# Attention of an audio tower on 8 cores: the first transfers of SyncE's queue in another order

## The chip, the cores and the metric
The kernel runs on the 8 cores of one Trainium2 chip. Each core normalises and attends to its own 8 of 64 sequences; there is no traffic between cores, but all share the chip's memory. The time is device microseconds of the slowest core. Before the change it is 341.03 us (median of 3 runs, 340.62 to 342.34).

## The reference, cut to what matters
The input `x` is (64, 256, 128). A 5-tap convolution with batch normalisation and ReLU gives `h` (64, 252, 128). Then

```python
q = (x @ Wq + bq).reshape(B, T, Hh, d)          # x: layer norm of h, 8 heads, d = 16
k, v, p = ...                                   # p: projected position embeddings, P = 511 rows
matrix_bd = rel_shift(q_v @ p.T)[:, :, :, :T] * scale
scores = (q_u @ k.T) * scale + matrix_bd
attn = softmax(scores)
out = (attn @ v) @ Wo + bo
```

and `h + out` goes through a last normalisation that is added to it. `rel_shift` skews each row of a score matrix by its own index; the kernel does that skew by writing the raw position scores to a scratch tensor in DRAM with one pitch and reading them back with another.

## The kernel before, in words
The first 157 us compute the batch statistics of all 64 sequences and the core's own convolution; the next few project queries and keys. The change is in the third block, `attend_block`.

A head's scores of the core's 8 sequences are made in two *halves* (queries 0 to 125 and 126 to 251). The halves run in the order head 0, head 1 (first query half), head 0, head 1 (second), then head 2, head 3 (*pair 1*) and so on: 16 halves. A half has 4 *steps* of 2 sequences each, so there are 64 steps, n = 0 to 63. A step is: position scores added on VectorE (L1332, `x_neg<-s_p,bd`), exponentials on ScalarE (L1266), division by the sum on GpSimd (L1105), transposition on TensorE (L1182) and a copy of it (L991), then the product with the values on TensorE (L1200, `o_p<-e_t,v_sb`), four steps behind the scores (L1153, `s_p<-k_stack,q_rows`).

The raw position scores come in 128 groups q (L1126, `raw_p<-p_stack,q_stack`), 8 for a half. Groups 0 to 23 are made ahead of step 0, and then each step makes two more, right behind its own score products: step n makes groups 24 + 2n and 25 + 2n, so step 4 makes group 32, the first of head 2. Four groups make one *chunk* c of `raw_sb`, two chunks a half.

All transfers of this block are issued by SyncE (SP), in one written order:
- `store_raw(c)` (L1035): chunk c to the scratch tensor, 544 KB. It waits until the four groups have been copied out of PSUM.
- `load_bd(half, part)` (L1047): the skewed half back from the scratch tensor, two transfers of 504 KB. It waits for the landing of both stores of that half. Step 4·half needs part 0, step 4·half + 2 part 1.
- `load_keys(head)` and `load_queries(head)` (L123, three transfers of 128 KB each): keys of heads 0 and 1 and queries of each head of the later pairs into `k_stack` and `q_stack`. Those of heads 0 and 1 for the queries were issued in the block before.

Three waits on TensorE and VectorE hang on these transfers:

```python
            def raw(q):            # L1113
                if g == 0:         # first group of a head: 0, 8, 32, 40, ...
                    pe.wait_ge(q_loaded[pair % Q_SLOTS][side], 16 * len(QUERY_SLOTS) * (pair // Q_SLOTS + 1))
            def scores(n):         # L1140
                if pair == 0 and a == 0 and n % HALF_STEPS == 0:
                    pe.wait_ge(k_loaded[0][side], 16 * len(KEY_SLOTS))      # n = 0 and n = 4
            def add_positions(n):  # L1323, n even
                    dve.wait_ge(bd_loaded[half % BUFFERS][n % HALF_STEPS // 2], 16 * (half // BUFFERS + 1))
```

GpSimd also waits for the queries of both heads of a pair before it reorders them for the scores (L1088); for pair 1 that is asked behind step 4.

Of the kernel before, what the change touches and what calls it, by code (L numbers as in the profile page):

```python
# [27 lines left out]
def wait(engine, semaphore, value):  # L28

    if value > 0:  # L30
        engine.wait_ge(semaphore, value)


def dram(ap, offset, pattern):
    return bass.AP(tensor=ap.tensor, offset=offset, ap=pattern)
# [80 lines left out]
def load_stack(sp, s, stack, parts, which, slots, head, loaded, only=None):  # L116

    pair, side = divmod(head, 2)
    place = pair % stack.shape[1]
    for slot, part in enumerate(slots):  # L120
        row = STACK * side + slot
        if only in (None, part):
            sp.dma_start(stack[row:STACK * (side + 1):STEP, place, :, :].rearrange("p x y -> p (x y)").bitcast(F32),  # L123
                         parts[head:PARTS:s.H, which, part, :].bitcast(F32)).then_inc(loaded[place][side], 16)
# [739 lines left out]
def attend_block(nc, s, movers, ident, eps, wv_sb, bv_rows, wo_sb, bo_rows, xn_t, parts, v_sb, p_stack, q_stack, k_stack, q_loaded,  # L864
# [26 lines left out]
    with ExitStack() as ctx:  # L891
# [59 lines left out]
        def half_of(m):  # L951
            pair, rest = divmod(m, 4)
            return 2 * pair + rest % 2, rest // 2
# [12 lines left out]
        def store_output(engine, f):  # L966
            a, batches = quarter(f)
            for first, end in OUT_ROWS[a]:
                engine.dma_start(dram(out, (batches.start * s.T + a * s.TT + first) * s.D,
                                      [[s.D, end - first], [s.T * s.D, 4], [1, s.D]]),  # L970
                                 h_tiles[first:end, a, batches, :])\
                  .then_inc(out_stored, 16)
# [4 lines left out]
        def wait_copied(engine, groups):  # L977
            wait(engine, raw_by_act, groups - by_dve(groups))
            wait(engine, raw_by_dve, by_dve(groups))
# [48 lines left out]
        @block.sync  # L1028
        def _(sp):
            def store_raw(c):  # L1030
                wait_copied(sp, s.CHUNK * (c + 1))
                half, i = divmod(c, CHUNKS)
                head, a = half_of(half)
                i += CHUNKS * a
                sp.dma_start(dram(scratch, head * scratch.shape[1] + s.CHUNK * i * s.group_step(),  # L1035
                                  [[s.PITCH, s.WROWS], [s.group_step(), s.CHUNK], [1, s.STORED]]),
                             raw_sb[:, c % RAW_SLOTS, :, :]).then_inc(raw_stored[c % RAW_SLOTS], 16)

            def load_bd(half, part):
                head, a = half_of(half)  # L1040
                for c in range(CHUNKS * half, CHUNKS * (half + 1)):
                    sp.wait_ge(raw_stored[c % RAW_SLOTS], 16 * (c // RAW_SLOTS + 1))

                wait(sp, s_summed, 2 * HALF_STEPS * (half - 3))
                query = s.B * s.PITCH - 1
                first, end = s.B // 2 * part, s.B // 2 * (part + 1)
                sp.dma_start(bd[:, half % BUFFERS, first:end, :],  # L1047
                             dram(scratch, head * scratch.shape[1] + s.TT * a * query + s.WIN - 1 + first * s.PITCH,
                                  [[query, s.TT], [s.PITCH, s.B // 2], [1, s.T]]))\
                  .then_inc(bd_loaded[half % BUFFERS][part], 16)  # L1050

            def load_queries(head):
                wait(sp, raw_ready, 2 * s.GROUPS * (head // 2 - Q_SLOTS + 1))
                wait(sp, q_turned, s.PAIRS * (head // 2 - Q_SLOTS + 1))
                load_stack(sp, s, q_stack, parts, QUERIES, QUERY_SLOTS, head, q_loaded)

            def load_keys(head):
                load_stack(sp, s, k_stack, parts, KEYS, KEY_SLOTS, head, k_loaded)


            for c in range(CHUNKS * HALVES):
                store_raw(c)
                half, late = divmod(c, CHUNKS)
                if c == CHUNKS - 1:
                    load_keys(0)
                if half >= 1 and late == 0:
                    load_bd(half - 1, 0)
                    load_bd(half - 1, 1)
                    if half == 1:
                        load_keys(1)  # L1070
                elif half >= 1:
                    pair, rest = divmod(half, 4)
                    if rest in (1, 2) and 2 * pair + rest + 1 < s.H:
                        load_queries(2 * pair + rest + 1)
            load_bd(HALVES - 1, 0)
            load_bd(HALVES - 1, 1)
            for f, done, count in ((0, out_by_dve, 4), (1, out_by_act, 4), (LAST, out_by_dve, 8)):
                sp.wait_ge(done, count)
                store_output(sp, f)
            sp.wait_ge(out_stored, 16 * 2 * (len(OUT_ROWS[0]) + len(OUT_ROWS[1])))  # L1080
# [31 lines left out]
        def _(pe):  # L1112
# [74 lines left out]
            def values(n):  # L1187

                head, _, batches = step(n)
                wait_weights(pe, n)  # L1190
                wait(pe, o_copied, n // 2)
                if n == 0:
                    pe.wait_ge(v_copied, 4 * s.PAIRS)
                rows = slice(2 * s.DK * (head // 2), 2 * s.DK * (head // 2 + 1))
                cols = slice(s.DK * (head % 2), s.DK * (head % 2 + 2))
                for i, b in enumerate(batches):
                    place = s.TT * (2 * (n % 2) + i)
                    for j in range(2):
                        c = s.TP * j + s.TT * i
                        last = nc.tensor.matmul(o_p[rows, place:place + s.TT], v_sb[:, b, j, head // 2, cols],  # L1200
                                                e_t[:, n % 2, c:c + s.TT], start=(j == 0), stop=(j == 1))
                last.then_inc(o_ready, 1)
# [251 lines left out]
```

## Time and profile before

| what | value |
|---|---|
| median of 3 runs | 341.03 us |
| the profiled execution | 340.45 us |
| its span on the slowest core (core 7) | 338.6 us, so 1.85 us lie around the span |
| spans of the other cores | 332.1 to 338.1 us |
| TensorE busy | 304.8 us (90%) |
| transfers on SyncE's queue | 51.12 MB, 51.1% of the 16 DMA engines' span |

The page shows one execution on the slowest core. Its time slices are an 8.5 us stretch each; the attention begins in slice 19 (at about 161 us). The rows further down come from the trace of the same execution, of core 7 unless a group names another core. A row of SyncE tells when the issuing instruction began and how long it ran, and not when the data landed; the landing is read from the chain of waits, from a row of transfers (median us from issue to landing), or from the instruction that waited for it.

### The profile page before, as it was taken

The page shows a single profiled execution, that of the slowest core. Times are in us where ns is not written, and L with a number is a line of the kernel's source. Part 1 is how long each engine was busy: PE and PEld are TensorE (multiplying, and loading weights), DVE is VectorE, ACT ScalarE, POOL GpSimd, SP SyncE. Part 2 cuts the span into 40 slices and gives each one's busy share as a digit, 9 for nine tenths or more (in the row PEclk, how much of TensorE's full clock was granted, in tenths as well). Part 3 has the DMA queues.
Part 4 walks back from the last instruction along what each step waited for, and adds up shares of the span by engine and source line. Part 5 has one row for each costly group of instructions (what it writes and reads, how often), then busy time and mean ns, then how long its engine had stood idle before and what let it go on. Part 6 is the DMA issues. An engine that isn't in the chain of part 4 may idle for free.

```text
span 338.6 us, 5695 instructions; the slowest of 8 cores (332.1 to 338.6 us)
## 1 busy us (share of the span) xinstructions
PE 304.8 (90%) x1787; PEld 233.8 (69%) x1787; DVE 216.0 (64%) x590; ACT 169.0 (50%) x478; POOL 153.6 (45%) x133
## 2 busy tenths in 40 slices
PE   1699999999999999478899999999999999999980
PEld 1588788788888887443775676777677776666770
DVE  0496999295545003388344777878788888875655
ACT  3315361403030002468339867888688877544562
POOL 1466503594993000340733484449443954444310
PEclk9999999999999999659655999999999999999996
DMA  7945014504011000001788988997899988863013
GB/s 183 235 132 200 0 29 167 194 20 176 0 47 48 3 1 2 2 0 60 220 228 242 289 242 257 298 283 242 258 277 302 275 251 252 260 189 124 1 40 84
DMA packets 44043, 51.74 MB, mean 153 GB/s; under 512 B 3959, under 2 KB 42198, under 8 KB 42894
## 3 DMA queue, kind: packets, MB, share of 16 engines
q1 hardware_dynamic: 43490, 51.12, 51.1%
q10 hardware_dynamic: 524, 0.25, 0.3%
q8 instruction: 15, 0.25, 0.3%
q14 instruction: 14, 0.11, 0.1%
HBM read 27.76 MB, written 18.86 MB: 138 GB/s over the span
## 4 chain that ended last, share of the span: by engine, by line
PE 29%; DMA 16%; ACT 6%; DVE 5%; issue 2%; SPq 1%; DVEq 0%; ACTq 0%
PE o_p L1200 12%; DMA scratch_scores<-raw_sb 9%; DMA bd<-scratch_scores 6%; PE e_p L1182 6%; PE s_p L1153 4%; PE o_p L1169 2%; ACT e_sb L1266 2%; PE raw_p L1135 1%; ACT parts L805 1%; PE raw_p L1219 1%; PE raw_p L1212 1%; ACT raw_sb L1252 1%; DVE y L1349 1%; DMA q_stack<-parts 1%; PE raw_p L1126 1%
## 5 line engine op out<-in xcount | busy, mean ns | idle before, releaser
L1105 POOL TENSOR_TENSOR e_sb<-e_sb,inverse 128x504 f32<-128x504 f32 x64 | 66.0, 1035 | 68.5 <-DVE inverse L1321 67.2
L385 PE MATMUL gram_p<-x_parts 128*128 128x512 f32 x336 | 83.2, 356 | 0.0
L1266 ACT ACTIVATE e_sb<-x_neg,neg_max 128x252 f32<-128x252 f32 x128 | 63.5, 499 | 29.8 <-DVE neg_max L1332 26.9
L1200 PE MATMUL o_p<-e_t,v_sb 128*32 128x128 f32 x512 | 67.5, 275 | 3.9 <-DVE y L1349 2.9
L385 PEld LDWEIGHTS gram_p<-x_parts 128*128 128x128 f32 x336 | 62.9, 188 | 11.0 <-issue 0.9
L318 POOL TENSOR_TENSOR x_raw<-x_raw,m_rows 128x3200 f32<-128x3200 f32 (+2 forms) x6 | 43.8, 7306 | 43.8 <-DMA x_raw<-in_x_rest 33.2
L1200 PEld LDWEIGHTS o_p<-e_t,v_sb 128*32 128x32 f32 x512 | 50.8, 109 | 14.8 <-issue 9.0
L1332 DVE CUSTOM_DVE_ANT_0 x_neg<-s_p,bd 128x252 f32<-128x252 f32 x128 | 48.2, 414 | 18.5 <-DMA bd<-scratch_scores 11.7
L388 PE MATMUL gram_p<-x_parts 128*128 128x512 f32 x112 | 44.3, 395 | 0.0
L1182 PE MATMUL e_p<-ident,e_sb 128*128 128x128 f32 x256 | 42.2, 288 | 0.5 <-POOL e_sb L1105 0.5
L1252 ACT ACTIVATE raw_sb<-raw_p 128x272 f32<-128x272 f32 x112 | 37.8, 387 | 9.6 <-PE raw_p L1126 9.2
L991 DVE COPY e_t<-e_p 128x512 f32<-128x512 f32 x56 | 38.3, 684 | 5.6 <-PE o_p L1200 3.6
L562 DVE TENSOR_TENSOR x_parts<-x_raw,x_parts 128x3200 fp32r<-128x3200 f32 (+2 forms) x6 | 25.2, 4204 | 19.1 <-ACT x_parts L490 19.1
L1126 PE MATMUL raw_p<-p_stack,q_stack 64*128 64x272 f32 x116 | 33.2, 368 | 2.9 <-PEq L676 2.0
L1182 PEld LDWEIGHTS e_p<-ident,e_sb 128*128 128x128 f32 x256 | 28.4, 143 | 10.6 <-issue 2.8
L1153 PE MATMUL s_p<-k_stack,q_rows 64*128 64x256 f32 x128 | 33.3, 344 | 0.5 <-ACT raw_sb L1252 0.5
L490 ACT ACTIVATE x_parts<-x_raw 128x3200 fp32r<-128x3200 f32 (+2 forms) x6 | 15.8, 2626 | 35.3 <-PE gram_p L388 25.7
L1153 PEld LDWEIGHTS s_p<-k_stack,q_rows 64*128 64x128 f32 x128 | 20.1, 196 | 15.1 <-issue 9.3
L555 DVE TENSOR_REDUCE sums<-x_raw 128x128 f32<-128x2688 f32 (+2 forms) x6 | 26.9, 4483 | 0.0
L1090 POOL CAST q_rows<-q_stack 128x512 fp32r<-128x512 f32 x16 | 18.2, 1151 | 15.9 <-DMA q_stack<-parts 13.8
L1266 ACT ACTIVATION_READ_ACCUMULATOR e_sb<-x_neg,neg_max 128x1 f32 x128 | 24.3, 190 | 0.0
L388 PEld LDWEIGHTS gram_p<-x_parts 128*128 128x128 f32 x112 | 21.0, 187 | 4.7
(178 smaller groups left out, 348.6 us busy)
## 6 DMA issues: line engine op xcount, KB each, us to landing
scratch_scores<-raw_sb SPq DMA_DIRECT2D x32, 544.0 KB, 7.8
bd<-scratch_scores SPq DMA_DIRECT2D x32, 504.0 KB, 5.7
x_raw<-in_x_rest SPq DMA_DIRECT2D x4, 1600.0 KB, 8.3
q_stack<-parts SPq DMA_DIRECT2D x24, 128.0 KB, 6.6
x_raw<-in_x_rest SPq DMA_DIRECT2D x1, 1536.0 KB, 10.3
x_in<-in_x_own SPq DMA_DIRECT2D x2, 512.0 KB, 9.1
x_raw<-in_x_rest SPq DMA_DIRECT2D x1, 768.0 KB, 7.6
p_stack<-pos_parts SPq DMA_DIRECT2D x24, 32.0 KB, 1.8
```

What stands on the lines that cost most here:

```text
L318: nc.gpsimd.tensor_tensor(data, data, m_rows[:, :].unsqueeze(1).to_broadcast([PARTS, SIZES[i] + HALO, s.D]), ALU.subtract).then_inc(centre ...
L385: nc.tensor.matmul(gram_p[bank][:, 0:2 * lags * s.D], high, data[:, t + lag:t + lag + lags, :, :].rearrange("p t a c -> p (t a c)"), start ...
L388: last = nc.tensor.matmul(gram_p[3][:, :], low, data[:, t + 1:t + s.CONTEXT, HIGH, :], start=first, stop=end)
L991: op(e_t[:, n % 2, :], e_p[n % 2][:, :]).then_inc(done, 1)
L1105: nc.gpsimd.tensor_tensor(data, data, inverse[:, n % E_SLOTS, :].unsqueeze(2).to_broadcast([s.TT, 2, s.T]), ALU.mult).then_inc(normed, 1)
L1126: nc.tensor.matmul(raw_bank(q)[0:s.WROWS, 0:s.STORED], queries, p_stack[rows, pair, window:window + s.STORED], start=True, stop=True)\
L1153: last = nc.tensor.matmul(s_p[n % 2][0:s.TT, s.TP * i:s.TP * (i + 1)], q_rows[rows, pair % Q_ROWS, b, s.TT * a:s.TT * (a + 1)], k_stack[ro ...
L1182: last = nc.tensor.matmul(e_p[n % 2][:, c:c + s.TT], e_sb[:, n % E_SLOTS, i, PARTS * j:PARTS * (j + 1)], ident[0:s.TT, 0:s.TT], start=True ...
L1200: last = nc.tensor.matmul(o_p[rows, place:place + s.TT], v_sb[:, b, j, head // 2, cols], e_t[:, n % 2, c:c + s.TT], start=(j == 0), stop=( ...
L1252: nc.scalar.activation(raw_sb[:, c % RAW_SLOTS, q % s.CHUNK, :], raw_bank(q)[0:s.WROWS, 0:s.STORED], ACT.Copy)\
L1266: nc.scalar.activation(e_sb[:, n % E_SLOTS, a, 0:s.T], x_neg[:, n % 2, a, :], ACT.Exp, scale=-1.0, bias=neg_max[:, n % 2, a:a + 1], accum_ ...
L1332: nc.vector.tensor_tensor_reduce(x_neg[:, n % 2, i, :], s_p[n % 2][0:s.TT, s.TP * i:s.TP * i + s.T], bd[:, half % BUFFERS, b, :], scale=-1 ...
```

## The change
Only the loop over the chunks on SyncE is changed, and only for chunks 2 to 5. No transfer is added or taken out, and no engine's own order but SyncE's is touched.

```diff
             for c in range(CHUNKS * HALVES):
-                store_raw(c)
+                if c != 5:
+                    store_raw(c)
                 half, late = divmod(c, CHUNKS)
                 if c == CHUNKS - 1:
                     load_keys(0)
                 if half >= 1 and late == 0:
+                    if half == 2:
+                        store_raw(c + 1)
                     load_bd(half - 1, 0)
                     load_bd(half - 1, 1)
+                elif half >= 1:
+                    pair, rest = divmod(half, 4)
                     if half == 1:
                         load_keys(1)
-                elif half >= 1:
-                    pair, rest = divmod(half, 4)
-                    if rest in (1, 2) and 2 * pair + rest + 1 < s.H:
+                    if half == 2:
+                        load_queries(2)
+                    if rest in (1, 2) and 2 * pair + rest + 1 < s.H and half != 1:
                         load_queries(2 * pair + rest + 1)
```

SyncE's queue in the attention, before the change, from the store of chunk 2 to the loads of half 2. `raw_sb` rows are stores, `bd` rows skewed loads; the two `q_stack` rows are the queries of head 2 and of head 3.

```order
L1035 DMA scratch_scores<-raw_sb 128x4x272 [waits raw_by_dve,raw_by_act]
L1047 DMA bd<-scratch_scores 128x4x252 [waits raw_stored1,raw_stored0] x2
L123 DMA k_stack<-parts 16x2048 x3
L1035 DMA scratch_scores<-raw_sb 128x4x272 [waits raw_by_dve,raw_by_act]
L123 DMA q_stack<-parts 16x2048 x3
L1035 DMA scratch_scores<-raw_sb 128x4x272 [waits raw_by_dve,raw_by_act]
L1047 DMA bd<-scratch_scores 128x4x252 [waits raw_stored3,raw_stored2] x2
L1035 DMA scratch_scores<-raw_sb 128x4x272 [waits raw_by_dve,raw_by_act]
L123 DMA q_stack<-parts 16x2048 x3
L1035 DMA scratch_scores<-raw_sb 128x4x272 [waits raw_by_dve,raw_by_act]
L1047 DMA bd<-scratch_scores 128x4x252 [waits raw_stored5,raw_stored4] x2
```

The same stretch of SyncE's queue after the change:

```order
L1035 DMA scratch_scores<-raw_sb 128x4x272 [waits raw_by_dve,raw_by_act]
L1047 DMA bd<-scratch_scores 128x4x252 [waits raw_stored1,raw_stored0] x2
L1035 DMA scratch_scores<-raw_sb 128x4x272 [waits raw_by_dve,raw_by_act]
L123 DMA k_stack<-parts 16x2048 x3
L1035 DMA scratch_scores<-raw_sb 128x4x272 [waits raw_by_dve,raw_by_act] x2
L1047 DMA bd<-scratch_scores 128x4x252 [waits raw_stored3,raw_stored2] x2
L123 DMA q_stack<-parts 16x2048 x6
L1035 DMA scratch_scores<-raw_sb 128x4x272 [waits raw_by_dve,raw_by_act]
L1047 DMA bd<-scratch_scores 128x4x252 [waits raw_stored5,raw_stored4] x2
```

The store of chunk 3 now stands ahead of head 1's keys, the store of chunk 5 ahead of the second skewed load, and the queries of head 2 have moved from ahead of the store of chunk 4 to behind the second skewed load, where those of head 3 follow at once.

## Rows read from the trace of the kernel before
**Rows 1.** page of core 7: granted clock and DMA share in 40 slices

```profile
PEclk9999999999999999659655999999999999999996
...
DMA  7945014504011000001788988997899988863013
```

**Rows 2.** cores: span and mean granted clock

```profile
core 2: 338.1 us, clock 0.932
...
core 7: 338.6 us, clock 0.937
```

**Rows 3.** chain that ended last, core 7: start us, us, what

```profile
173.20 7.80 DMA scratch_scores<-raw_sb
...
181.06 5.82 DMA bd<-scratch_scores
```

**Rows 4.** SyncE's issues in order of time, core 7: start us, us, instruction

```profile
170.21 2.89 SPq L123 DMA_DIRECT2D k_stack<-parts  x3
...
173.20 0.51 SPq L1035 DMA_DIRECT2D scratch_scores<-raw_sb  x1
...
173.76 3.04 SPq L123 DMA_DIRECT2D q_stack<-parts  x3
...
176.89 0.83 SPq L1035 DMA_DIRECT2D scratch_scores<-raw_sb  x1
...
181.06 1.67 SPq L1047 DMA_DIRECT2D bd<-scratch_scores  x2
...
182.82 0.46 SPq L1035 DMA_DIRECT2D scratch_scores<-raw_sb  x1
...
191.50 0.92 SPq L1047 DMA_DIRECT2D bd<-scratch_scores  x2
```

**Rows 5.** load issued 181.52 (core 7), 185.38 (core 2): last, us to landing

```profile
bd<-scratch_scores SPq DMA_DIRECT2D x1, 504.0 KB, 7.1
...
bd<-scratch_scores SPq DMA_DIRECT2D x1, 504.0 KB, 5.8
```

**Rows 6.** TensorE, core 2, then core 7: raw product of group 32

```profile
187.94 0.59 PE L1126 MATMUL raw_p<-p_stack,q_stack 64*128 64x272 f32 x1
...
184.04 0.59 PE L1126 MATMUL raw_p<-p_stack,q_stack 64*128 64x272 f32 x1
```

**Rows 7.** VectorE, core 7: the first step with the second skewed load

```profile
187.04 0.42 DVE L1332 CUSTOM_DVE_ANT_0 x_neg<-s_p,bd 128x252 f32<-128x252 f32 x1 [2.20 <-DMA bd<-scratch_scores]
```

**Rows 8.** TensorE, values of step 0 and step 48: cores 2, 4, 7

```profile
191.38 0.84 PE L1200 MATMUL o_p<-e_t,v_sb 128*32 128x128 f32 x6
...
293.62 1.06 PE L1200 MATMUL o_p<-e_t,v_sb 128*32 128x128 f32 x8
...
185.91 1.06 PE L1200 MATMUL o_p<-e_t,v_sb 128*32 128x128 f32 x8
...
287.69 1.06 PE L1200 MATMUL o_p<-e_t,v_sb 128*32 128x128 f32 x8
...
187.67 1.06 PE L1200 MATMUL o_p<-e_t,v_sb 128*32 128x128 f32 x8
...
293.84 1.03 PE L1200 MATMUL o_p<-e_t,v_sb 128*32 128x128 f32 x8 [0.57 <-DVE y L1349]
```

**Rows 9.** stretches, core 7, last core 2: busy of engines, PEclk, DMA share, GB/s

```profile
165.00:175.00 10.00, 10.00 (x40) 8.34 (x38) 4.14 (x16) 2.85 (x8) 7.01 (x5) 0.50 0.88 230
...
183.00:187.00 4.00, 4.00 (x19) 2.75 (x18) 0.69 (x1) 2.54 (x9) 1.02 (x1) 0.56 0.76 192
...
187.00:190.00 3.00, 3.00 (x22) 2.17 (x20) 2.96 (x13) 2.43 (x9) 1.72 (x2) 1.00 1.17 333
...
177.00:188.00 11.00, 9.85 (x38) 6.93 (x37) 5.03 (x25) 7.85 (x26) 3.09 (x3) 0.50 0.98 272
```

**Rows 10.** TensorE, core 1, at half clock: group 32, and values of step 0

```profile
184.43 0.59 PE L1126 MATMUL raw_p<-p_stack,q_stack 64*128 64x272 f32 x1
...
188.97 0.64 PE L1200 MATMUL o_p<-e_t,v_sb 128*32 128x128 f32 x2
```


## The prediction
> **What bounds the kernel now.** I read the page first, then the cores, then the chain of waits, and last the first 30 us of the attention instruction by instruction. The page [rows 1], in slices of 8.5 us, shows TensorE at full clock except in two stretches before 190 us, and the DMA engines busy nine tenths and more from slice 19 on. The list of cores [rows 2] shows that the time is a maximum over near equals: core 7 ends at 338.6, core 2 at 338.1.
>
> The chain of core 7 passes through the transfers that this change moves: store of chunk 3 from 173.20, 7.8 us, then the second skewed load from 181.06, 5.8 us [rows 3]; the first step that needs that load waits 2.20 us for it [rows 7]. So there is something to win. But core 2 has no such loss. What separates them shows in the stretch from the values of step 0 to those of step 48 [rows 8]: 106.2 us on core 7 (187.67 to 293.84), 102.2 on core 2 (191.38 to 293.62), and 101.8 on core 4 (185.91 to 287.69). I take core 4's 101.8 as the time that TensorE's own work needs there. Core 7 loses 4.4 us to late transfers in it, core 2 only 0.4. Core 2 is late because it started the attention late, and it is bound by TensorE's own row of work.
>
> **What is moved, and what it costs.** In the old queue [rows 4] SyncE issues head 1's keys at 170.21, store 3 at 173.20, head 2's queries from 173.76 to 176.80, store 4 at 176.89, the second skewed load at 181.06 and store 5 at 182.82.
>
> *Store 3 ahead of the keys.* It no longer stands behind three issues of 2.89 us together. Behind the first skewed load SyncE is free at 170.21 [rows 4], so I put the store at 170.5 to 171, if its groups are copied by then. It has 384 KB less ahead of it, but the DMA engines are already backed up: a transfer takes 7 to 8 us here from issue to landing [rows 3, 5]. I expect it to land 1 to 2 us earlier, near 179.5, and the second skewed load to be issued then. The keys are issued 0.7 us later and land near 181; step 4's scores ask for them at 184.0. That costs nothing, and would cost if they came 3 us later still.
>
> *Store 5 ahead of the second skewed load.* Store 5 now precedes that load in the queue and the queries do not: 544 KB more and 384 KB less ahead of it. With issue 1.5 us earlier the load lands 0 to 1.5 us earlier than 187.0. In exchange half 2's load can follow early, since both of its stores are on their way.
>
> *Head 2's queries behind the second skewed load.* This is the term that decides. Group 32 is the first of head 2, stands inside step 4, between its two score products, and waits for those queries on TensorE. Before, it runs at 184.04 on core 7 and at 187.94 on core 2, with no wait beside it [rows 6]. After the change the queries are issued behind both halves of the second skewed load, so not before 181, and what has to move first is everything up to that load. Their landing is worked out from the landing of the load's second transfer before the change: 181.52 + 7.1 = 188.6 on core 7, 185.38 + 5.8 = 191.2 on core 2 [rows 5]. The queries were already ahead of it there, so moving them behind it adds nothing to the sum of bytes; store 5 does: 544 KB, 557 kB, at 333 GB/s (the rate of 187 to 190 us [rows 9]) is 1.7 us. From that goes what the engines idled before: DMA share 0.76 over 183 to 187 us on core 7 is 1.0 us; core 2 has 0.98 over 177 to 188, so I credit it 0.6 only, for the earlier start of store 3 [rows 9]. The queries land at 188.6 + 1.7 - 1.0 = 189.3 on core 7 and at 191.2 + 1.7 - 0.6 = 192.3 on core 2. TensorE stands 5.3 us on core 7 (189.3 less 184.0) and 4.4 us on core 2 (192.3 less 187.9). Everything behind stands with it: the second score product of step 4, so the step's addition on VectorE, so exponentials, copies of raw groups and GpSimd. Bounds of this stall: 2 us, if the engines serve as at their best stretch and the load's read latency is hidden, and 7 us, if the six query transfers slow each other.
>
> The Trainium skill (DMA: Bandwidth & Descriptors, Queues, rings and completion order) says that descriptors are consumed in ring order but that completion is not first in, first out per issuing engine. If the queries overtook a whole load they would land nearly 2 us earlier; no row here shows an overtaking of that size, and it is part of rival B.
>
> *Resuming.* From group 32 to the values of step 0 core 7 needs 3.6 us (184.04 to 187.67 [rows 6, 8]), with the clock rising on the way; core 1, whose clock stayed at 1.2 GHz, needs 4.5 us (184.43 to 188.97 [rows 10]). After a stand of some 5 us the clock should come back later than it did, and I take 4.0. The values of step 0 then begin at 192.3 + 4.0 = 196.3 on core 2, 4.9 us later than 191.4, and at 193.3 on core 7, 5.6 later.
>
> On the clock: TensorE is busy 10.00 of 10 us from 165 to 175 and still at 0.50 [rows 9], so being busy does not by itself bring the 2.4 GHz here. The Trainium skill (TensorE: Matmul & The Clock Gate, What's actually happening) says that "the default state is throttled, and activity releases the throttle". By that the clock would be back soon after the queries land, which is rival A; by the row it need not be.
>
> *What the stand absorbs.* Later transfers were late for TensorE; when TensorE is later, they are not. That gives back up to 4.4 us on core 7 and 0.4 on core 2. The sum is 5.6 - 4.4 = +1.2 us on core 7 (338.6 to 339.8) and 4.9 - 0.4 = +4.5 us on core 2 (338.1 to 342.6). The end is core 2's. With the 1.85 us around the span the execution takes 344.4. The profiled execution before is 340.45, 0.6 under the median of the runs; I leave that out, since another core may be the late one in other runs. Forecast 344.4 us, own range 342.9 to 346.2.
>
> **The rivals.** "No change" is what lies within 0.5%, 1.7 us, of 341.03, about what a measurement of this kernel can tell: 339.3 to 342.7.
>
> A, the clock comes back at once. TensorE resumes in about 2.6 us (4.5 divided by 1.7; an estimate from the half speed stretch and from the share of it that waits on nothing but TensorE) and not 4.0. Core 2 ends at 338.1 + 4.5 - 1.4 = 341.2, the execution at 343.0. For it: the clock rose within the stretch in which step 4 ran on core 7 [rows 9]. Against: 10 busy us at half clock.
>
> B, the stand is short, under 2.5 us, because the queries overtake or because memory is less loaded when the stores go in a block. Core 2 ends near 339.8, the execution at 341.6: no change. For it: the engines idle 1.0 us of 183 to 187 on core 7. Against: the load on core 2's engines.
>
> C, faster: the chain of stores and skewed loads is the bound, and the change starts it earlier. If TensorE did not stand, core 7 would win its 4.4 us, and core 2 its 0.4: the maximum would be 337.7, the execution 339.5 or, where core 7's kind of loss makes the slowest core, a bit less. Place: the 2.20 us wait of VectorE [rows 7] and its kind in the later halves. It decides only if head 2's queries land before 184 on core 7, which asks for under 3 us from their issue where such transfers take 6 to 8 us.
>
> D, worse: the stand brings a longer stretch at 1.2 GHz. Every 4 us more of it costs 2. The execution ends at 347.
>
> **How the numbers follow.** Forecast 0.48, A 0.17, B 0.17, C 0.08, D 0.10. Slower by over 0.5%: the forecast, D and most of A (0.14), 0.72. No change: B and the rest of A, 0.20. Faster: C, 0.08. The range runs from 341.2 (in B) to 347.0, leaving out C and the far end of D.
>
> **What would show it.** In the profile after: a wait of TensorE at the raw product of L1126 for `q_stack`, one time, 3 to 6 us long, in step 4 of every core; no wait of VectorE of 2 us for the second skewed load, since the scores are later than it; the rise of the clock 3 to 7 us later than at 186.5 (0.56 over 183 to 187 us is 0.5 us at full speed [rows 9]); fewer and shorter waits for `bd` after 190 us, and the values of step 0 to 48 in close to 101.8 us on all cores; half 2's skewed load issued before 189 instead of at 191.50 [rows 4]. If the wait at L1126 is missing or under 1 us, the deciding term is wrong. If it is there and the time has not grown, what was absorbed is wrong, and core 2's kind of slack was larger than its 0.4 us.

## The result, and the profile after

The changed kernel takes 345.81 us (median of 4 runs, 344.78 to 346.93); the kernel before, run beside it, 340.82. The ratio is 1.0126, 95% interval 1.0088 to 1.0163: slower by about 4.3 us. The forecast was 344.4, slower, and lies 1.4 us below. Ratios here and below leave out executions in a slower state of the chip; among the changed kernels below this touches only e3_busy, three of ten (348.0, 348.5 and 362.2 us), and with the first two counted its median would be 1.0055 of the kernel before, still under the change's 1.0126.

The page of the profiled execution, with its slowest core (now core 1), clock and DMA share in 40 slices of 8.6 us, and the first line of its chain of waits:

```profile
span 344.0 us, 5695 instructions; the slowest of 8 cores (339.3 to 344.0 us)
...
PEclk9999999999999999559555599999999999999996
DMA  7954032513011000003989978999999888950013
...
PE 41%; DMA 7%; DVE 1%; SPq 1%; ACT 1%; issue 0%; DVEq 0%
```

Against [rows 1] the slices at half clock go on to about 197 us, one slice further than before. And the chain rests less on stores and skewed loads: TensorE has 41% of it and transfers 7%, where the kernel before had

```profile
PE 29%; DMA 16%; ACT 6%; DVE 5%; issue 2%; SPq 1%; DVEq 0%; ACTq 0%
```

The list of cores, as in [rows 2]:

```profile
core 0: 343.5 us, clock 0.926
core 1: 344.0 us, clock 0.917
core 2: 343.3 us, clock 0.923
...
core 7: 339.3 us, clock 0.926
```

Core 7, the slowest before, is now the fastest but for a tie, and has gained nothing: 339.3 against 338.6. Cores 0, 1 and 2 end at 343.3 to 344.0. Which core is last differs between executions: 1, 2, 4 and 0 in the four.

SyncE's issues on core 1 in order of time, which answer to [rows 4]:

```profile
170.53 0.49 SPq L1035 DMA_DIRECT2D scratch_scores<-raw_sb  x1
171.07 3.34 SPq L123 DMA_DIRECT2D k_stack<-parts  x3
174.51 1.73 SPq L1035 DMA_DIRECT2D scratch_scores<-raw_sb  x2
179.89 1.35 SPq L1047 DMA_DIRECT2D bd<-scratch_scores  x2
181.29 3.80 SPq L123 DMA_DIRECT2D q_stack<-parts  x6
185.20 0.52 SPq L1035 DMA_DIRECT2D scratch_scores<-raw_sb  x1
186.02 1.67 SPq L1047 DMA_DIRECT2D bd<-scratch_scores  x2
```

Store 3 goes at 170.53, the keys at 171.07, stores 4 and 5 from 174.51, the second skewed load at 179.89, and the queries of heads 2 and 3 from 181.29 to 185.1. Half 2's skewed load is issued at 186.02. The order is what the change says.

The chain of waits of core 1 in the same stretch (start us, us, what):

```profile
179.89 0.36 SPq L1047
...
182.65 9.53 DMA q_stack<-parts
...
192.22 0.82 PE raw_p L1131 x2
```

The last of head 2's three query transfers is issued at 182.65, lands 9.53 us later at 192.18, and TensorE's raw product follows at 192.22. TensorE itself, on core 1 and then core 2, with the idle time before an instruction in brackets; these rows answer to [rows 6] and [rows 8]:

```profile
183.32 0.58 PE L1158 MATMUL s_p<-k_stack,q_rows 64*128 64x256 f32 x1
192.22 0.59 PE L1131 MATMUL raw_p<-p_stack,q_stack 64*128 64x272 f32 x1 [8.32 <-DMA q_stack<-parts]
...
196.77 1.77 PE L1205 MATMUL o_p<-e_t,v_sb 128*32 128x128 f32 x8
...
299.27 1.06 PE L1205 MATMUL o_p<-e_t,v_sb 128*32 128x128 f32 x8
...
191.47 0.59 PE L1131 MATMUL raw_p<-p_stack,q_stack 64*128 64x272 f32 x1 [5.12 <-DMA q_stack<-parts]
...
196.01 1.92 PE L1205 MATMUL o_p<-e_t,v_sb 128*32 128x128 f32 x8
...
298.87 1.06 PE L1205 MATMUL o_p<-e_t,v_sb 128*32 128x128 f32 x8
```

The first line is the first score product of step 4 on core 1. Then TensorE stands 8.32 us (5.12 on core 2) inside step 4, waiting for `q_stack`. On the eight cores this one wait is 8.3, 8.3, 5.1, 4.0, 3.6, 4.6, 4.9 and 4.7 us. From group 32 to the values of step 0 it takes 4.55 us on core 1 (192.22 to 196.77) and 4.54 on core 2 (191.47 to 196.01). From there to the values of step 48 it takes 102.5 and 102.9 us.

VectorE on core 1, the step that waited 2.20 us for the skewed load in [rows 7]:

```profile
192.88 0.42 DVE L1337 CUSTOM_DVE_ANT_0 x_neg<-s_p,bd 128x252 f32<-128x252 f32 x1 [8.76 <-PE s_p L1158]
```

It now waits 8.76 us, and for the scores (`s_p`), no more for the load. Last, the stretches of core 1, columns as in [rows 9]:

```profile
183.00:192.00 9.00, 0.90 (x3) 0.28 (x1) 0.69 (x1) 1.26 (x5) 0.30 (x1) 0.50 1.00 259
192.00:195.00 3.00, 2.78 (x12) 1.95 (x13) 1.69 (x7) 1.56 (x5) 1.03 (x1) 0.50 1.08 335
195.00:199.00 4.00, 4.00 (x19) 2.77 (x20) 1.04 (x6) 2.55 (x10) 2.07 (x2) 0.59 0.96 310
```

From 183 to 192 us TensorE is busy 0.90 of 9 us, while the DMA engines run at a share of 1.00. Afterwards it is busy 2.78 of 3 us from 192 to 195 and still at 0.50; the clock comes back within the last stretch, at 198.3 (0.59 over 195 to 199).

### The profile page after: what moved, and what is told of

The parts are those of the page before. It is cut to its first block, busy times and chain, and to the rows that moved or that the text cites. A ratio compares the mean times of both kernels' runs of the same rounds, so it can differ in the third digit from the quotient of the medians.

```text
span 344.0 us, 5695 instructions; the slowest of 8 cores (339.3 to 344.0 us)
## 1 busy us (share of the span) xinstructions
PE 305.8 (89%) x1787; PEld 234.0 (68%) x1787; DVE 215.9 (63%) x590; ACT 171.8 (50%) x478; POOL 152.5 (44%) x133
## 4 chain that ended last, share of the span: by engine, by line
PE 41%; DMA 7%; DVE 1%; SPq 1%; ACT 1%; issue 0%; DVEq 0%
PE o_p L1205 19%; PE e_p L1187 11%; PE s_p L1158 7%; DMA scratch_scores<-raw_sb 4%; DMA q_stack<-parts 3%; PE raw_p L1140 2%; PE raw_p L1224 1%; PE raw_p L1217 1%; SPq L1047 1%; PE raw_p L1131 1%; DVE stats L1359 0%; ACT raw_sb L1257 0%; SPq L123 0%; PE s_p L1217 0%; DVE h_sb L1381 0%
## 5 line engine op out<-in xcount | busy, mean ns | idle before, releaser
L1205 PE MATMUL o_p<-e_t,v_sb 128*32 128x128 f32 x512 | 68.4, 277 | 0.9 <-DVE y L1354 0.9
L318 POOL TENSOR_TENSOR x_raw<-x_raw,m_rows 128x3200 f32<-128x3200 f32 (+2 forms) x6 | 42.8, 7136 | 44.4 <-DMA x_raw<-in_x_rest 34.0
L562 DVE TENSOR_TENSOR x_parts<-x_raw,x_parts 128x3200 fp32r<-128x3200 f32 (+2 forms) x6 | 19.1, 3179 | 19.1 <-ACT x_parts L490 19.1
L1131 PEld LDWEIGHTS raw_p<-p_stack,q_stack 64*128 64x128 f32 x116 | 19.2, 204 | 13.6 <-DMA q_stack<-parts 11.9
```

The lines of the kernel that those rows point to most:

```text
L318: nc.gpsimd.tensor_tensor(data, data, m_rows[:, :].unsqueeze(1).to_broadcast([PARTS, SIZES[i] + HALO, s.D]), ALU.subtract).then_inc(centre ...
L1131: nc.tensor.matmul(raw_bank(q)[0:s.WROWS, 0:s.STORED], queries, p_stack[rows, pair, window:window + s.STORED], start=True, stop=True)\
```

## The experiments

The theory, *stand*: the loss is TensorE's wait for head 2's queries, called the stand below. To it belongs *clock*: a part of the loss is that TensorE resumes at 1.2 GHz. The first rival, *stores*: stores in a block lengthen all transfers. The second, *chain*: the loop of stores and skewed loads paces the slowest core. Seven kernels were run; ratios are to the kernel before, measured beside each on the same chip, with their 95% intervals. The change, e1 to e4, and e6 to e8 were measured at three different times, each with its own runs of the kernel before (medians 340.82, 342.53 and 343.05 us), so times are compared by their ratios, and differences of ratios across these groups are the less sure.

| kernel | ratio | interval |
|---|---|---|
| the change | 1.0126 | 1.0088 to 1.0163 |
| e1_q2_back | 0.9984 | 0.9952 to 1.0017 |
| e2_q2_alone | 1.0147 | 1.0096 to 1.0197 |
| e3_busy | 1.0048 | 1.0018 to 1.0078 |
| e4_q2_first | 1.0048 | 1.0010 to 1.0087 |
| e6_s3_alone | 0.9993 | 0.9963 to 1.0024 |
| e7_q2_back_ahead | 0.9958 | 0.9932 to 0.9984 |
| e8_before_ahead | 1.0034 | 1.0001 to 1.0068 |

### e1_q2_back: one move undone
The changed kernel, with the queries of head 2 back ahead of the store of chunk 4. Written out, the first part of the queue against that of the change:

```diff
 store_raw(3)
 load_keys(1)
+load_queries(2)
 store_raw(4)
 store_raw(5)
 load_bd(1, 0)
 load_bd(1, 1)
-load_queries(2)
 load_queries(3)
```

> The changed kernel with one move undone: the queries of head 2 go back to just ahead of the store of chunk 4; store 3 ahead of head 1's keys and store 5 ahead of the second skewed load stay. Theory 'stand' (TensorE waits for head 2's queries at the first raw product of step 4 and that is the whole loss): the wait for q_stack at the raw product is under 1 us and the time is 339.5 to 342, level with the kernel before (340.8). Rival 'stores' (the loss comes from the stores in a block, which lengthen every transfer from 7-8 us to 8-11 us): the time stays at 343 or more with no TensorE wait for q_stack.

Measured: 0.9984, no difference from the kernel before, and the whole loss of the change is gone. TensorE on its slowest core (core 0):

```profile
187.72 0.59 PE L1136 MATMUL raw_p<-p_stack,q_stack 64*128 64x272 f32 x1
...
192.27 1.06 PE L1210 MATMUL o_p<-e_t,v_sb 128*32 128x128 f32 x4
```

Group 32 runs at 187.72 with no wait beside it. From there on TensorE waits for `q_stack` on no core. The stores stand in a block in this kernel too, so they alone do not make the loss.

### e2_q2_alone: the one move made
The kernel before, with head 2's queries moved behind the second skewed load and nothing else:

```diff
 store_raw(3)
-load_queries(2)
 store_raw(4)
 load_bd(1, 0)
 load_bd(1, 1)
+load_queries(2)
 store_raw(5)
 load_queries(3)
```

> The kernel before with only the queries of head 2 moved behind the second skewed load; stores and keys stand as before. Theory 'stand': TensorE waits at the first raw product of step 4, some 1.7 us less than in the changed kernel, since store 5 is not ahead of the queries: 3 to 5 us on most cores, time 343 to 345. Rival 'stores': no loss beyond 0.5%, time 340 to 342.

Measured: 1.0147, as slow as the change or slower; the 343 to 345 expected would be a ratio of 1.0065 to 1.0123. TensorE on its slowest core (core 7), with the first score product of step 4 ahead of the wait:

```profile
188.76 0.58 PE L1163 MATMUL s_p<-k_stack,q_rows 64*128 64x256 f32 x1
193.04 0.59 PE L1136 MATMUL raw_p<-p_stack,q_stack 64*128 64x272 f32 x1 [3.70 <-DMA q_stack<-parts]
...
197.59 1.21 PE L1210 MATMUL o_p<-e_t,v_sb 128*32 128x128 f32 x8
```

The waits on the eight cores are 3.7 to 7.2 us, within the expected 3 to 5 on six of them. That core also started its attention late (step 4 at 188.76), so the slowest core need not be the one with the longest wait. With e1 this settles the place of the loss from both sides. The stand was expected 1.7 us shorter than in the changed kernel, for want of store 5 ahead of the queries, and it is not: from the first score product of step 4 to the queries' landing it is 5.5 us in the mean of eight cores here (4.2 to 7.7), and 6.0 in the changed kernel (4.1 to 8.9). The two kernels also differ in the place of store 3, and the spread over the cores is wider than the difference, so this does not give a price for store 5.

### e3_busy: the stand kept, the clock held
The changed kernel with products that fill the stand and whose result is overwritten (their one added wait is for the values that all products with `v_sb` need):

```diff
+                if q == 4 * HALF:
+                    pe.wait_ge(v_copied, 4 * s.PAIRS)
+                    for _ in range(14):
+                        nc.tensor.matmul(o_p[:, :], movers[:, HIGH, 0, :], parts[:, KEYS, HIGH, 0:2 * s.TP], start=True,
+                                         stop=True)
                 if g == 0:
                     pe.wait_ge(q_loaded[pair % Q_SLOTS][side], 16 * len(QUERY_SLOTS) * (pair // Q_SLOTS + 1))
```

> The changed kernel with 14 further products of 512 columns on TensorE right ahead of its wait for head 2's queries, their result overwritten later; they fill the stand and do nothing else. Theory 'clock' (about 2 us of the loss is that TensorE resumes at 1.2 GHz after the stand): the clock is at 2.4 GHz when the queries land, from group 32 to the values of step 0 takes 2.6 to 3.2 us instead of 4.54, and the time is 343 to 344.5. Rival 'stand only' (the clock costs nothing beyond what later slack gives back): 345 to 346.5, as the changed kernel.

Measured: 1.0048, against 1.0126 of the change; the intervals do not meet. e2, which has the stand without the products and was measured beside this kernel, has 1.0147. TensorE on core 3:

```profile
183.86 0.58 PE L1163 MATMUL s_p<-k_stack,q_rows 64*128 64x256 f32 x1
184.37 5.38 PE L1126 MATMUL o_p<-parts,movers 128*128 128x512 f32 x14
190.97 0.39 PE L1136 MATMUL raw_p<-p_stack,q_stack 64*128 64x272 f32 x1 [1.22 <-DMA q_stack<-parts]
...
193.55 1.06 PE L1210 MATMUL o_p<-e_t,v_sb 128*32 128x128 f32 x8
```

The 14 products take 5.38 us of the stand, and the raw product still starts only with the queries' landing. But from there to the values of step 0 it takes 2.58 us (190.97 to 193.55), where the change needs 4.54. Five of the eight cores have this 2.58, and the clock had risen on them by 189.2. On the other three the stand outlasted the products by 1.8 to 3.0 us of wait, the clock fell again at 192.1 to 194.1, and 3.6 to 4.3 us were needed. Adding work to TensorE made the kernel about 2.6 us faster than the change (0.0078 of 341), more than theory *clock* expected (343 to 344.5 would be 1.0064 to 1.0108). On the five cores the resumption gives 1.96 us of that, and the stretch from step 0 to step 48 up to 1.1 more (101.78 us against 101.8 to 102.9).

This is what full clock behind the stand is worth, and not a share of the change's 4.3 us. The kernel before resumed at half clock as well, for part of the way or all of it: from group 32 to the values of step 0 it takes 3.44 us on core 2 [rows 6, 8] and 4.54 on core 1 [rows 10], on its eight cores 3.4 to 4.6. So against the kernel before the change lost only 0 to 1.1 us in this piece; e3 is faster in it than the kernel before was.

The clock's own rows say the same. It fell at 161 to 166 us in all three kernels. In the kernel before it stayed at 0.50 for 23.9 us on five cores and 27.3 on three, in the changed kernel for 30.7 or 34.1, and in e3 for 23.9 on all eight, before the second fall on three of them. So the products did not bring the full clock earlier than the kernel before had it; they kept an idle TensorE from putting it off.

### e4_q2_first: the queries ahead of everything
The kernel before with head 2's queries at the head of the attention's queue, where the DMA engines idle:

```diff
+load_queries(2)
 store_raw(0)
 store_raw(1)
 ...
 store_raw(3)
-load_queries(2)
 store_raw(4)
```

> The kernel before with only the queries of head 2 moved to the head of SyncE's attention queue, ahead of store 0, where the DMA engines idle for some 2 us. Theory 'stand': TensorE never waits for q_stack, as before; what is left is 384 KB less ahead of the second skewed load, so it lands 0 to 1.5 us earlier: 339 to 341. Rival 'transfer chain' (the skewed loads bound the slowest core): the first waits of VectorE for bd shrink and the time falls by 1.5 us or more, below 339.3. If the stores 0 and 1 are late by the 1.7 us that the issues take, the first skewed load is late and the time is 341 to 342.

Measured: 1.0048 (1.0010 to 1.0087), slower, by neither the first nor the second expectation; only the side remark on late stores points that way, and its 341 to 342 (1.0006 to 1.0035) holds the lower part of the interval. TensorE does not wait for `q_stack`. The queries land at 164.4 to 167.9 us, 18 to 20 us before they are asked for. But VectorE's waits for skewed loads over 180 to 300 us on core 7 (us in total, times, longest) are

```profile
DVE x_neg L1342 <- DMA bd<-scratch_scores: 14.9, 12, 3.4
```

and in the kernel before, on the same core number,

```profile
DVE x_neg L1332 <- DMA bd<-scratch_scores: 11.7, 11, 2.2
```

The stretch from the values of step 0 to those of step 48 takes 103.2 to 108.3 us on its cores, against 101.8 to 106.2 before. The first half of the second skewed load, which has 384 KB less ahead of it, lands 3.0 us behind step 4's first score product in the mean of eight cores, where it was 1.4 before. So a transfer that comes far too early costs as well. That it does so by delaying the first stores, and with them the loop of store, landing and reload, is argued from these waits: store 0 lands at 168.2 us on core 7 and at 166.8 before. Of the loss here no part is a wait for `q_stack`.

### e6_s3_alone: one swap
The kernel before with store 3 ahead of head 1's keys:

```diff
+store_raw(3)
 load_keys(1)
-store_raw(3)
 load_queries(2)
```

> The kernel before with one swap: store 3 ahead of head 1's keys. Queries of head 2 stay ahead of the store of chunk 4, store 5 behind the second skewed load. Theory 'stand': no TensorE wait for q_stack above 0.5 us, the time within 0.5% of before (ratio 0.995 to 1.003), the second skewed load issued 1 to 2 us earlier against scores(4) than before. Rival 'keys' (head 1's keys come too late for step 4 and cost): a wait at the scores of step 4 and a ratio above 1.005.

Measured: 0.9993, no difference, and no wait at the scores of step 4. The second skewed load is issued 4.8 us ahead of step 4's first score product in the mean of eight cores, where it was 3.0: 1.8 us earlier, as the prediction had it for this swap. Its first half lands only 0.3 us earlier against that product (1.1 us behind it, and 1.4 before), and the swap is neither gain nor loss.

Between this kernel and e1 only store 5 differs, which e1 has ahead of the second skewed load. That first half lands 3.0 us behind the product in e1 and 1.1 here: 1.9 us for store 5, near the prediction's 1.7. It costs e1 no time that these ratios show.

### e7_q2_back_ahead and e8_before_ahead: both stores ahead in all halves
The rule that the change applies to half 2, for every later half, once on top of e1_q2_back and once on top of the kernel before:

```diff
-            for c in range(6, CHUNKS * HALVES):
-                store_raw(c)
-                half, late = divmod(c, CHUNKS)
-                if late == 0:
-                    load_bd(half - 1, 0)
-                    load_bd(half - 1, 1)
-                else:
-                    ...
+            for half in range(3, HALVES):
+                store_raw(CHUNKS * half)
+                store_raw(CHUNKS * half + 1)
+                load_bd(half - 1, 0)
+                load_bd(half - 1, 1)
+                ...
```

> The kernel e1_q2_back (both stores ahead, queries of head 2 back at their old place) with the same rule for all later halves: both stores of a half are issued ahead of the skewed load of the half before. Theory 'chain' (on the late cores the loop store, landing, skewed load, next store paces the rest: 102 to 108 us from the values of step 0 to step 48 instead of 101.8): these stretches fall to 101.8 to 102.5 us on all cores and the ratio is 0.985 to 0.995. Rival 'TensorE' (the slowest core is late at its start and bound by its own row, so late loads cost the maximum nothing): ratio 0.996 to 1.003.

> The kernel before, with its order of chunks 0 to 5 untouched, and both stores of a half ahead of the skewed load of the half before from chunk 6 on. Theory 'chain': the gain comes from the later halves, ratio 0.985 to 0.997, step 0 to step 48 within 101.8 to 103.5 us; the first four stalls stay. Rival 'TensorE': 0.997 to 1.003.

Measured: 0.9958 (0.9932 to 0.9984) with the new first orders, 1.0034 (1.0001 to 1.0068) with the old. The first is the one kernel here that is faster than the one before, by 0.4%, and faster than the change by 1.7%; it falls on the border of what either theory foresaw. Its waits on core 1 over 180 to 300 us, of VectorE and then of TensorE:

```profile
DVE x_neg L1340 <- DMA bd<-scratch_scores: 4.8, 1, 4.8
...
PE s_p L1161 <- DVE neg_max L1340: 1.7, 1, 1.7
```

On this core one wait of 4.8 us is left, for the second skewed load; all later loads are in time. But the waits of the eight cores together are not shorter than before: 1.7 to 5.6 us a core in e7, 3.9 in the mean, against 0 to 11.7 and 3.1 in the mean. The stretch from step 0 to step 48 is not 101.8 to 102.5 us on all cores, as I expected, but 101.8 to 106.4; the longest is core 1's, with that one wait and a clock that falls behind it (0.5 from 193.8 to 197.2 us). So the profile does not show where the 0.4% comes from, and since the interval of e7 meets that of e1 (0.9952 to 1.0017), it is not shown that the rule for the later halves gives any of it.

The second, e8, came out just above what either theory foresaw. On its core 1 TensorE, and the stretch around it:

```profile
203.37 1.44 PE L1208 MATMUL o_p<-e_t,v_sb 128*32 128x128 f32 x8 [3.05 <-DVE y L1354]
...
203.00:206.00 3.00, 2.63 (x15) 1.96 (x16) 2.66 (x11) 2.70 (x10) 2.79 (x3) 0.64 1.11 291
```

TensorE stands 3.05 us for one late load and the clock falls to 0.64 in the mean of the stretch, by the trace to 0.5 from 203.8 to 207.3. The waits for skewed loads are fewer there too (4.1 us in two), and yet the stretch from step 0 to step 48 is 106.4 us on that core, as long as the 106.2 of core 7 before with its eleven waits of 11.7 us. That one long wait costs more than several short ones fits this; no run isolates it.

## Why the prediction held, and where it missed

**The deciding term held.** The wait at the raw product of group 32, on every core, once, was forecast at 3 to 6 us; it is 3.6 to 5.1 on six cores and 8.3 on two. e1 and e2 show that it is the cause: the loss goes with this one move and comes with it.

**Its size on the late cores was too small.** The step "their landing is worked out from the landing of the load's second transfer before the change" gave 4.4 us on core 2 and 5.3 on core 7; measured are 5.1 and 4.7. But it gave no spread, and cores 0 and 1 have 8.3. There the last query transfer took 9.5 and 10.0 us from issue to landing, where the prediction has 6 to 8 for such transfers; its bound of 7 us for the stand was passed on both. What makes two cores slower is not settled: over 183 to 192 us their DMA engines are as good as always busy (shares 0.95 and 1.00) but move 228 and 259 GB/s, where the other six move 294 to 317 at shares of 1.03 to 1.07.

**The terms of the two stores.** The prediction put 1.7 us for store 5 and credited core 2 with 0.6 for the earlier store 3, 1.1 together; that credit was a guess without a row. Both together, the change against e2, delay the queries by 0.4 us in the mean, within the spread over the cores; store 5 alone, e1 against e6, delays the first half of the second skewed load by 1.9. So the 1.7 stands as a price at that load, and how much of it reaches the queries is not settled. The second skewed load "0 to 1.5 us earlier" held on core 7, for which it was said: it lands 1.7 us behind step 4's first score product instead of 2.8. In the mean of the cores it missed: 2.3 us behind where it was 1.4.

**Resuming was too short.** This is the term of the sum that was mis-sized on every core: 4.0 us was taken, between 3.6 and 4.5, and all eight cores took 4.52 to 4.55, the value of the half clock throughout [rows 10]. The clock came back at 193.0 to 198.3, 6.5 to 12 us later than the 186.5 of core 7 before, where the prediction had 3 to 7; on core 7 itself it was 6.9, and over all cores the rise was at 184.7 to 191.6 before.

The row that I weighed against the Trainium skill (TensorE: Matmul & The Clock Gate, What's actually happening), ten busy microseconds at 0.50 [rows 9], was the better guide to the resumption than rival A: behind the stand, too, TensorE was busy 2.78 of 3 us and stayed at 0.50. Yet e3 agrees with the page's sentence: with TensorE kept going the throttle was released before the queries came, 23.9 us after it had set in, where the idle stand put that off to 30.7 or 34.1.

Rival A's 2.6 us for a resumption at full clock was an estimate; e3 measures 2.58.

**The sum on core 2.** Its end at 343.3 is 0.7 us above the 342.6 of the sum, and that is part luck. The stand, group 32 delayed by 5.7 us instead of 4.4, gives 1.3 more, the resumption 0.5 more, and the stretch to step 48 (102.9 instead of 101.8) 1.1 more; against this, core 2 reached step 4 at 185.8 in this execution and not at 187.9. The rest of the 1.4 us is that the slowest core is another one, core 1 at 344.0, with the long stand.

The prediction reads the DMA engines as busy nine tenths and more from slice 19 on; the digits up to slice 34 are 8 and 9, with two of 7 [rows 1]. No term hung on it.

**What the stand absorbs** held. The stretch from step 0 to step 48 is 101.8 to 102.9 us on all cores, where it was 101.8 to 106.2 [rows 8]. On core 7 the values of step 0 begin 9.8 us after step 4's first product instead of 3.6; of these 6.2 us the later stretch gives 3.8 back, and since it also reached step 4 1.6 us earlier in this execution, it ends 0.7 us later than before. That a core with little slack would set the maximum, and not the core that was slowest before, is the step that carried the sign. It is only part of the matter: core 2 is late by its late start, and cores 0 and 1 by a stand of 8.3 us, which the prediction did not have; core 0 had 1.8 us of slack to give (103.7 to 101.9) and is late all the same.

**The rivals.** The prediction gives two ranges, 342.9 to 346.2 and 341.2 to 347.0; the measured 345.81 lies in both. B needed a stand under 2.5 us, which no core has. C fell: nothing of the queries came before 184. D was in part right, since the half clock went on up to 12 us longer than before. Its longer part was priced as an addition of its own, though it is the same event as the forecast's 4.0.

## What to carry to other kernels

Before a load is moved down an ordered queue, find its first consumer, and on which engine that stands in line; here one group of 128, in the middle of a step, held TensorE for 3.6 to 8.3 us. In a kernel timed by the slowest of several cores, take the sum on the core without slack: the one that the page shows may be the one that can absorb most. A stand of some microseconds can cost twice on TensorE: here once as wait, and once because the return of the full clock was put off until behind it.

## What was not expected of the hardware

Filler products in a stand made the kernel faster: 1.0048 with them, 1.0126 without. The queries landed at the same point, 5.9 us behind step 4's first score product in the mean of eight cores with them and 6.0 without. And a busy TensorE can stay at 1.2 GHz for long: it was at 0.50 for 10.00 busy us of 10 before step 0 [rows 9] and for the 4.5 us behind the stand. In e3 it rose to 2.4 GHz while the filler products ran, as long after its fall as on five cores of the kernel before. Two of eight cores, side by side on one chip, moved 228 and 259 GB/s where the others moved 294 to 317; why is open.
